# Two heads on separate row halves of the matmul array, and row maxima over 1024 keys at a time

### Which function is being tuned?

```python
# layer 0: 16 heads of 16, T = 1024 keys (written for any T)
scores = jnp.einsum('bhqd,bhkd->bhqk', q, k) * attn_scale[0]
same_block = idx[:, None] // CHUNK == idx[None, :] // CHUNK      # CHUNK = 64
mask = (idx[None, :] > idx[:, None]) & same_block
scores = jnp.where(mask[None, None], -jnp.inf, scores)
w = jax.nn.softmax(scores, axis=-1)
out = jnp.einsum('bhqk,bhkd->bhqd', w, v)
...
# layer 1: 8 heads of 32
attn = jnp.einsum('bhqd,bhkd->bhqk', q, k) * scale
attn = jax.nn.softmax(attn, axis=-1)
attn_out = jnp.einsum('bhqk,bhkd->bhqd', attn, v)
```

### What does the change do?

In the first attention a stack takes 48 rows (49 with the row of the maxima), and the two sides of a pair lie on rows 0 to 48 and 64 to 112 of one tile. Each product uses the row half of its side. The order of steps goes side 0, side 0, side 1, side 1, and the max products run in an order with the other side beside it for the most part. The mask is added by two products of 64 columns with 64 rows each. In both attentions two halves of 512 keys fill a pair of adjacent banks, one `reduce_max` reads all 1024, and `psA` is a ring of two such pairs; the joining `tensor_tensor` goes away. The row of the maxima is written by two DMAs in the first attention, and GpSimd no longer sets the query slots.

```diff
-        q_slot, k_slot = ([sb_in(r0, f"{n}_slot{s}", [P, 2, T], F32R) for s in range(Pairs.SLOTS)] for n in "qk")
+        q_slot, k_slot = ([sb_in(r0, f"{n}_slot{s}", [P, T], F32R) for s in range(Pairs.SLOTS)] for n in "qk")
...
     def head_of(self, step):
-        return step // QUAD, step % QUAD // 2, step % 2
+        return step // QUAD, step % 2, step % QUAD // 2
...
     def max_of(self, i):
-        return item // (2 * NT), item % (2 * NT) // 2, item % 2
+        return i // 2 % 2, i // 4, i % 2
...
-                        dve.wait_ge(max_ps.sem, max_ps.at(k + 1))
-                        if r < s0.MAXES:
-                            ins = dve.reduce_max(maxes[:, p % 2, r:r + 1], item_bank(k), AX.X)
+                        dve.wait_ge(max_ps.sem, max_ps.at(n + 1))
+                        if i < s0.HALVES:
+                            side, t, _ = s0.max_of(i)
+                            ins = dve.reduce_max(maxes[:, p % 2, side * NT + t:side * NT + t + 1], max_banks(n)[:, :], AX.X)
...
-                        if r == s0.MAXES - 1:
-                            dve.wait_ge(max_taken.sem, max_taken.at(k + 1))
-                            m = maxes[:, p % 2, :].rearrange("p (c h) -> p c h", h=2)
-                            joined.on(dve.tensor_tensor(max_joined[:, :], m[:, :, 0], m[:, :, 1], ALU.max))
...
+                def add_mask(bank, mask, side, last):
+                    r = s0.rows(side, s0.SIDE_ROWS)
+                    for b in range(2):
+                        ins = mm(bank[:, b * P // 2:(b + 1) * P // 2], shift_ident[r, (1 - b) * P // 2:(1 - b) * P // 2 + P], mask[r, r], False, last and b == 1)
+                    return ins
...
-                        if k >= s0.RING:
-                            pe.wait_ge(max_taken.sem, max_taken.at(k - s0.RING + 1))
+                        if n >= 2 and i % 2 == 0:
+                            pe.wait_ge(max_taken.sem, max_taken.at(n - 1))
...
-                            ins = mm(item_bank(k), q_slot[slot][0:s0.MAX_ROW, side, t * P:(t + 1) * P],
-                                     k_slot[slot][0:s0.MAX_ROW, side, half_cols(half)], True, not here)
+                            ins = mm(max_banks(n)[:, half_cols(half)], q_slot[slot][r, t * P:(t + 1) * P], k_slot[slot][r, half_cols(half)], True, not here)
                             if here:
-                                ins = mm(item_bank(k)[:, c:c + P], ident_b[:], mask_qk[:], False, True)
+                                ins = add_mask(max_banks(n)[:, t * P:(t + 1) * P], mask_qk, side, True)
...
-                    ins = mm(bank, k_slot[slot][0:s0.MAX_ROW + 1, side, kt * P:(kt + 1) * P],
-                             q_slot[slot][0:s0.MAX_ROW + 1, side, half_cols(half)], True, not here)
+                    r = s0.rows(side, s0.PARTS + 1)
+                    ins = mm(bank, k_slot[slot][r, kt * P:(kt + 1) * P], q_slot[slot][r, half_cols(half)], True, not here)
...
-                            ins = dve.reduce_max(maxes_e[:, p % 2, r:r + 1], expert_item_bank(k), AX.X)
+                            ins = dve.reduce_max(maxes_e[:, p % 2, side * NE + t:side * NE + t + 1], max_banks(n)[:, :], AX.X)
```

More of the change, by code:

```diff
@@ L69, with key, maxes_of, halves_by @@
     SLOTS = 3
-    MAX_ROW = 96
+    SIDE_ROWS = P // 2
+    PARTS = 3 * HD0
     STEPS = 2 * 2 * NT
-    MAXES = 2 * NT * 2
-    ITEMS = MAXES + 1
-    RING = 4
+    HALVES = 2 * NT * 2
     START = 6
     LEAD = 14
-    TURN_DELAY = 5
+    TURN_DELAY = 4
     Q_PARTS, K_PARTS = "HHL", "HLH"
+    def key(self, pair, i):
+        if i < self.HALVES:
+            return pair * self.HALVES + i
+        return (pair + 1) * self.HALVES + (self.TURN_DELAY if pair else 0) - 0.5
     def stream(self):
-        late = lambda p, i: (p, i + self.TURN_DELAY + 0.5) if p and i == self.MAXES else (p, i)
-        return sorted(((p, i) for p in range(self.PAIRS) for i in range(self.ITEMS)), key=lambda pi: late(*pi)[0] * self.MAXES + late(*pi)[1])
-    def items_by(self, pair, step):
+        return sorted(((p, i) for p in range(self.PAIRS) for i in range(self.HALVES + 1)), key=lambda pi: self.key(*pi))
+    def maxes_of(self, stream):
+        taken, at = -1, []
+        for _, i in stream:
+            taken += i % 2 == 0
+            at.append(taken)
+        return at
+    def halves_by(self, pair, step):
         lead = self.START + (self.LEAD - self.START) * (step + 1) // self.STEPS if pair == 0 else self.LEAD
-        return min(self.ITEMS * self.PAIRS, self.ITEMS * (pair + 1) + lead + self.ITEMS * (step + 1) // self.STEPS)
-    def max_of(self, item):
-        return item // (2 * NT), item % (2 * NT) // 2, item % 2
+        upto = self.HALVES * (pair + 1) + lead + step + 1
+        return sum(self.key(p, i) < upto for p in range(self.PAIRS) for i in range(self.HALVES + 1))
+    def max_of(self, i):
+        return i // 2 % 2, i // 4, i % 2
     def head_of(self, step):
-        return step // QUAD, step % QUAD // 2, step % 2
+        return step // QUAD, step % 2, step % QUAD // 2
     def group_of(self, pair, half, side):
         return 2 * (half ^ (pair % 2)) + side
+    def rows(self, side, n):
+        return slice(self.SIDE_ROWS * side, self.SIDE_ROWS * side + n)
 class ExpertPairs:
@@ L109 @@
     STEPS = 2 * NT
-    MAXES = 2 * NE * 2
-    ITEMS = MAXES + 1
-    RING = 4
+    HALVES = 2 * NE * 2
     START = 6
-    LEAD = 9
-    TURN_DELAY = 3
+    LEAD = 10
+    TURN_DELAY = 4
     PROBS = 4
@@ L118, with max_of @@
     Q_PARTS, K_PARTS = "HHL", "HLH"
+    key = Pairs.key
     stream = Pairs.stream
-    items_by = Pairs.items_by
-    def max_of(self, item):
-        return item // (2 * NE), item % (2 * NE) // 2, item % 2
+    maxes_of = Pairs.maxes_of
+    halves_by = Pairs.halves_by
+    def max_of(self, i):
+        return i // (2 * NE), i % (2 * NE) // 2, i % 2
     def head(self, pair, side):
@@ L158, in build @@
         mask_kq = sb("mask_kq", [P, P], BF16)
-        ident_b = sb("ident_b", [P, P], BF16)
+        shift_ident = sb("shift_ident", [P, 3 * P // 2], BF16)
         ones = sb("ones", [P, CS])
@@ L319, in build @@
         STREAM = s0.stream()
+        MAX_AT = s0.maxes_of(STREAM)
         proj_ps, high, low = sig("proj_ps"), sig("high"), sig("low")
@@ L346, in build @@
         STREAM_E = se.stream()
+        MAX_AT_E = se.maxes_of(STREAM_E)
         e_keys_ps, e_queries_ps, e_high, e_low = sig("e_keys_ps"), sig("e_queries_ps"), sig("e_high"), sig("e_low")
@@ L445, in pair_proj_bank, with max_banks @@
             return psO[:, half_cols(half)] if name == "q" else psB[half][:, :]
-        def item_bank(k):
-            return psA[k % s0.RING // 2][:, half_cols(k % 2)]
+        def max_banks(n):
+            return psA[n % 2]
         FOUR_BANKS = (s0.PAIRS - 2) * s0.STEPS + 26
@@ L556, in pair_stacks @@
                                 for i in (i for i, part in enumerate(parts) if part == level):
-                                    pair_in[p][side].on(sp.dma_start(stack[i * HD0:(i + 1) * HD0, side, :].bitcast(F32),
+                                    pair_in[p][side].on(sp.dma_start(stack[s0.SIDE_ROWS * side + i * HD0:s0.SIDE_ROWS * side + (i + 1) * HD0, :].bitcast(F32),
                                                                      HL[name + level][src:src + HD0, :].bitcast(F32)))
                 def pair_row(p):
-                    sp.wait_ge(max_taken.sem, max_taken.at(STREAM.index((p, s0.MAXES)) + 1))
-                    row_in.on(sp.dma_start(q_slot[p % s0.SLOTS][s0.MAX_ROW:s0.MAX_ROW + 1, :, :].rearrange("o s (t p) -> o (s t) p", p=P).bitcast(F32),
-                                           max_row[p % 2][:].bitcast(F32)))
+                    sp.wait_ge(max_taken.sem, max_taken.at(MAX_AT[STREAM.index((p, s0.HALVES))] + 1))
+                    for side in range(2):
+                        at = s0.SIDE_ROWS * side + s0.PARTS
+                        row_in.on(sp.dma_start(q_slot[p % s0.SLOTS][at:at + 1, :].rearrange("o (t p) -> o t p", p=P).bitcast(F32),
+                                               max_row[p % 2][side * NT:(side + 1) * NT, :].bitcast(F32)))
                 for p in range(s0.SLOTS):
@@ L663, in _ @@
                     rstd_of(LN_FIRST[h], halves[h])
-                for dst, src in ((mask_qk, "mask_qk"), (mask_kq, "mask_kq"), (ident_b, "ident")):
+                own(pool.memset(shift_ident[:], 0.0))
+                for dst, src in ((mask_qk, "mask_qk"), (mask_kq, "mask_kq")):
                     in_masks.on(pool.dma_start(dst[:], a[src]))
+                for side in range(2):
+                    r = s0.rows(side, s0.SIDE_ROWS)
+                    in_masks.on(pool.dma_start(shift_ident[r, P // 2:P], a["ident"][r, r]))
                 done(const_set, pool.memset(ones[:], 1.0))
@@ L985, in _, with take_maxes @@
                 taken = [0]
[L987 to L991, removed]
-                        dve.wait_ge(max_ps.sem, max_ps.at(k + 1))
-                        if r < s0.MAXES:
```

(112 more changed lines are left out.)

41 lines of the change are left out of this document (18 added, 23 removed).

### Where does the old version spend its time?

One profiled execution on the slowest core, in us unless ns is written; L12 is line 12 of the kernel. 1 busy time (PEld: TensorE's weight loads), 2 busy tenths in 40 slices (PEclk: granted clock), 3 DMA queues, 4 the chain that ended last, 5 costly groups with the idle time before them and its releaser, 6 DMA issues.

```text
span 622.0 us, 6777 instructions; the slowest of 8 cores (607.7 to 622.0 us)
## 1 busy us (share of the span) xinstructions
PE 552.4 (89%) x2448; PEld 297.1 (48%) x2448; DVE 433.1 (70%) x737; ACT 266.3 (43%) x452; POOL 158.1 (25%) x135
## 2 busy tenths in 40 slices
PE   3799999999999799989988796788987669899996
PEld 3455444444444344444465464564744454444432
DVE  3478999998898977743179999951396478755402
ACT  1211666666656366657602232213382042244452
POOL 3600012221161550030024269424011553000000
PEclk9998999999999799999998797979999776688887
DMA  7652402030202040031000000000001305330000
GB/s 213 186 101 48 141 1 52 2 52 1 52 2 51 1 103 17 1 127 62 1 0 1 0 1 1 0 1 1 1 0 58 77 2 135 93 77 1 1 25 9
DMA packets 16001, 26.39 MB, mean 42 GB/s; under 512 B 7872, under 2 KB 11232, under 8 KB 15584
## 3 DMA queue, kind: packets, MB, share of 16 engines
q1 hardware_dynamic: 15536, 25.86, 16.5%
q0 software_dynamic: 432, 0.10, 0.2%
HBM read 13.38 MB, written 1.57 MB: 24 GB/s over the span
## 4 chain that ended last, share of the span: by engine, by line
PE 64%; DVE 26%; issue 3%; DMA 3%; ACT 1%; POOL 1%; SPq 0%; POOLq 0%; DVEq 0%
PE psB L516 21%; PE psA L516 21%; PE psO L516 18%; DVE maxes L994 3%; DVE q_t L381 2%; DVE q_e L377 2%; DVE maxes_e L1282 2%; DVE q_e L376 2%; DVE mid L383 1%; DVE mid_max L370 1%; DMA wmod<-in_wmod 1%; DVE max_joined L1005 1%; DVE xn L1153 1%; DMA yT<-u_scratch 1%; DVE sp_l L1217 1%
## 5 line engine op out<-in xcount | busy, mean ns | idle before, releaser
L994 DVE TENSOR_REDUCE maxes<-psA 128x1 f32<-128x512 f32 x256 | 162.1, 679 | 26.8 <-PE psA L516 25.9
L837 ACT ACTIVATE probs<-psB 128x512 f32<-128x512 f32 x236 | 137.2, 597 | 91.5 <-PE psB L516 85.8
L516 PE MATMUL psA<-k_slot,q_slot 96*128 96x512 f32 x256 | 114.1, 468 | 4.6 <-DVE maxes L994 3.9
L516 PE MATMUL psB<-q_slot,k_slot 97*128 97x512 f32 x236 | 106.3, 457 | 0.6 <-ACT probs L837 0.5
L516 PEld LDWEIGHTS psA<-k_slot,q_slot 96*128 96x128 f32 x256 | 48.7, 195 | 49.6 <-DVE maxes L994 42.1
L516 PE MATMUL psO<-probs,v_mem 128*17 128x512 f32 x512 | 68.2, 605 | 0.3 <-ACT probs L837 0.3
L516 PEld LDWEIGHTS psB<-q_slot,k_slot 97*128 97x128 f32 x236 | 45.8, 196 | 19.0 <-ACT probs L837 16.1
L1282 DVE TENSOR_REDUCE maxes_e<-psA 128x1 f32<-128x512 f32 x64 | 40.1, 681 | 20.9 <-PE psA L516 20.9
L932 ACT ACTIVATE probs_e<-psB 128x512 f32<-128x512 f32 x56 | 31.3, 597 | 51.9 <-PE psB L516 51.9
L516 PE MATMUL psO<-probs_e,v_e 128*64 128x512 f32 x128 | 41.1, 728 | 0.0
L699 POOL TENSOR_TENSOR rden_wide<-rden,ones 128x512 f32<-128x512 f32 x8 | 8.4, 1048 | 116.7 <-DVE rden L1034 116.7
(11 more groups left out here) (278 smaller groups left out, 873.7 us busy)
## 6 DMA issues: line engine op xcount, KB each, us to landing
w_late<-in_w_late SPq DMA_DIRECT2D x1, 2816.0 KB, 10.0
k_slot<-split_kH SPq DMA_DIRECT2D x32, 64.0 KB, 2.3
q_slot<-split_qH SPq DMA_DIRECT2D x32, 64.0 KB, 2.3
k_e_slot<-split_e_kH SPq DMA_DIRECT2D x16, 128.0 KB, 2.3
wmod<-in_wmod SPq DMA_DIRECT2D x1, 1536.0 KB, 17.4
x<-in_x SPq DMA_DIRECT2D x4, 256.0 KB, 6.0
wmod<-in_wmod SPq DMA_DIRECT2D x1, 1024.0 KB, 13.9
k_slot<-split_kL SPq DMA_DIRECT2D x16, 64.0 KB, 2.3
```

The source lines that it names most:

```text
L516: return nc.tensor.matmul(o, l, r, start=first, stop=last, **kw)
L837: exp_done.on(act.activation(probs[group % 2][:, j, :], pair_bank(u)[1], ACT.Exp))
L994: ins = dve.reduce_max(maxes[:, p % 2, r:r + 1], item_bank(k), AX.X)
```

### How fast was the old version?

| what | value |
|---|---|
| device time, median of 3 runs | 618.95 us (613.99 to 619.08) |
| the profiled execution: time of its slowest core (span) | 622.0 us, cores from 607.7 us |
| PE busy | 552.4 us, 89% |
| DVE busy | 433.1 us, 70% |
| ACT busy | 266.3 us, 43% |
| POOL busy | 158.1 us, 25% |
| chain that ended last | PE 64%, DVE 26%, issue 3%, DMA 3% |
| weight load of a mask product | 98 ns mean |
| max reduction over 512 keys, experts | 64 times, 681 ns mean |

### What happened to the run time?

The edit cost 15.7% of the run time.

The changed kernel is slower: 712.89 us against 618.30 us, ratio 1.157 with a 95% interval of 1.149 to 1.165. The profiled execution's slowest core took 708.9 us, the one before 622.0 us. In some executions of either kernel the cores of one die have a lower clock than the others; the ratio leaves them out.

What follows compares the result with a forecast made beforehand. PE was taken as full in the first attention, with DVE the next bound; 19 us from 60 to 200 us, 5 us from 200 to 250 us and zero for the experts sum to 24 us, giving 595 us, range 580 to 615.

Steps and rivals of the forecast that it cites:

- a DVE that becomes the bound: First attention, 60 to 200 us: the gain stops at DVE, whose 129 us of work become 116.
- the same of the two row halves: First attention: row-half products overlap as value products do (eight in 0.98 us); eight score and max products cost some 1.6 us.
- about 2.6 us for a quad: First attention: PE's need for four steps with their value products and masks, where a quad took 3.63 us.
- 14% (140 us to 121): First attention, 60 to 200 us: with a few waits the 140 us become about 121, 19 us less.
- the exponentials and the ring: 200 to 250 us, mostly bound by PE: these take over with two bank pairs, so only 5 us gain counted.
- A smaller danger: PE, now with gaps, is granted a lower clock; no time and no chance of its own given.
- the joins and half of its reductions: First attention, DVE's saving: joins 5.8 us in 140, and 0.1 us for each of 71 reductions, 7 us.
- The attention over experts: Bound by PE on the same tiles as before, it loses only DVE time off the path: zero.
- The strongest way to a slower kernel: Row halves don't overlap; PE pays for some 250 additional mask products, about 0.1 us each: 640 us; slower by over 1%, 0.10.

### Why was the prediction wrong?

I predicted 595 us, 24 us faster, from a PE that overlaps two heads and a DVE that becomes the bound. It came out 94.6 us slower than the kernel before, 712.89 us. In what follows a pair is two heads, one on each row half, and a quad is four steps with their eight value products; a pair has eight quads.

The main cause is the granted clock of PE. In the first attention the slowest core of the changed kernel gets 0.50, the 1.2 GHz level, from 100 to 200 us and 0.52 on the mean from 100 to 240 us, where the kernel before gets 0.98; its eight cores get 0.52 to 0.74 there. Eight value products that the change doesn't touch take 1.84 instead of 0.98 us, and the exponentials of that attention stretch over 323.3 instead of 240.4 us: 82.9 of the 86.9 us between the two profiled spans. Some 13 of the 82.9 us aren't the clock's: they also came with the row halves undone. What lowers the clock is the change to products of 48 or 49 rows in 64-row tiles. With the row halves alone undone the clock was 0.91 to 0.96 on the eight cores from 100 to 240 us, and the kernel took 645.42 us. With 64-row tiles kept but both heads on the same rows, so that nothing overlaps, it took 785.62 us at 0.50 to 0.55, though PE was busy 139.08 of 140 us on its slowest core. With the row halves and the order of sides that goes with them put into the kernel before, it took 740.15 us at 0.50 to 0.55.

Step by step:

- The value products already overlap, and I expected the same of the two row halves. The overlap itself is there. In the timeline of the changed kernel, at full clock in the last pair, where `psB` takes the scores of one side and `psA` those of the other, two products start 0.01 us apart (in the quad from 128.4 us of the kernel before, neighbours of 512 columns start 0.23 us or more apart):

```profile
372.05 0.49 PE L530 MATMUL psB<-q_slot,k_slot 49*128 49x512 f32 x1
...
372.06 0.50 PE L530 MATMUL psA<-q_slot,k_slot 49*128 49x512 f32 x1
```

  The Trainium skill, "TensorE: Matmul & The Clock Gate", Part 3, says that products in different row groups run at the same time; the trace agrees.

- PE was to need about 2.6 us for a quad, so that DVE became the bound. This step failed even where the clock was full. On core 1 one whole pair ran at 1.00: it took 30.50 us, and the same pair took 29.96 us in the kernel before, also at 1.00. So at full clock the change gained nothing, where I had counted 14% (140 us to 121). PE worked 26.72 us of this pair instead of 29.92, 3.2 us less and not the 8 us that 2.6 instead of 3.63 us for each of eight quads would give. DVE worked 25.59 of the 30.50 us: neither is full. In a quad of 3.39 us the products alone make 2.7, near my 2.6; the rest is mainly the exponential of 0.61 us that the third score product waits for, since there are two score banks. Once in the pair, from 186.6 to 189.9 us, the chain of waits runs through the reductions of DVE, which hold the only two bank pairs. I had counted the exponentials and the ring only for 200 to 250 us; they hold from the start.

- "A smaller danger is that PE, now with gaps, is granted a lower clock." This was the decisive point, and I sized it at nothing and gave it the wrong reason. Not gaps: the kernel with both heads on the same rows has PE busy for 99% of the stretch from 100 to 240 us and on its slowest core never leaves 0.50 in it. The Trainium skill, "TensorE: Matmul & The Clock Gate", Part 1, says that the gate goes by how busy PE has been recently. Here the busy time of the profile doesn't tell the level: 139.08 of 140 us at 0.50 with half-height tiles, 131.29 of 140 us at 0.94 with full height. And with 256 full-height products added to the changed kernel its eight cores got 0.76 to 0.89 in that stretch instead of 0.52 to 0.74, although the kernel became slower as a whole, 758.87 us.

- DVE was to lose the joins and half of its reductions. Right in kind: 1218 ns for 1024 keys against 2 x 676 for two halves. It was worth nothing here, since DVE then sat idle for 63.5 of 140 us before these reductions, nearly all of it waiting for PE.

- The attention over experts was to lose only DVE time off the path, worth zero. It cost 4.2 us: from its first to its last exponential it is 70.4 us instead of 66.2, on core 0 of either kernel and both at 1.00 for the last 60 us. There PE waits 5.7 us for the maxima in the ring of two bank pairs, and waited 2.3 us for them and their join in the ring of four banks. With the row halves undone it is 70.5 us, so this comes with the merged maxima and their ring.

- The strongest way to a slower kernel was to be that the row halves don't overlap, 640 us. Right side, wrong mechanism, and too small by 73 us.

- The rest of the change, without the row halves, was not free either: 645.42 us, 1.041 times the kernel before (1.032 to 1.051). There the exponentials of the first attention begin 8.4 us later and last 13.0 us longer, with PE waiting 11.3 instead of 3.9 us for the maxima in the ring of two bank pairs. With the new order of sides and the two DMAs alone they begin 6.3 us later and last as long as before; 3.9 us of that is PE waiting for the stack of side 1. That kernel took 647.34 us, part of it at a clock of 0.81 that it was granted more often, why is open; its core that had 0.99 in the first attention took 616.6 us, and the fastest core of the kernel before 607.7.

What stays open besides: how the granted clock follows from the rows of the products, and whether the height of the tile or the number of rows used counts. Half-height products don't always bring the lower level: the changed kernel had 1.00 from 350 to 400 us, and its core 1 had 0.98 from 160 to 220 us. A run with score products at full height and max products at half took 877.03 us at 0.50, but its changes of height slowed PE by themselves.

### What carries over to other kernels?

Before putting small contractions on row halves of the array, ask what clock PE will get: zero rows that fill a 128-row tile were worth 140 us here (645.42 against 785.62 us, the second mask product included), and with them PE had 0.91 to 0.96 of the 2.4 GHz instead of 0.50 to 0.55. Look at the granted clock first in every window; here the untouched value products nearly doubled their time, 0.98 to 1.84 us, because the clock had moved and not their work. And count the chain through the engines and the banks between them, here the two score banks with the exponential and the two bank pairs with the reduction, before shortening one engine: at full clock PE's 3.2 us less in a pair turned into waiting.

### What did the runs show that I had not expected?

- A PE busy 139.08 of 140 us from 100 to 240 us stayed at the lower clock level from 80 to 380 us. Only the rows of its score and max products, and the mask in two products, set it apart from a kernel at 0.94.
- Two cores running the same program in the same execution took 665.6 and 708.9 us, and the longer time went with the lower granted clock (0.855 and 0.772 on the mean).
- At the same full clock a pair of heads took 30.50 us with the row halves and 29.96 us without, although PE worked 3.2 us less.
- Alternating 64-row and 128-row products costs about 0.29 us for each change at the lower level (starts 0.72 us apart against 0.43). The Trainium skill, "TensorEngine Tiling (Array Packing)", Key Properties, says that a change of the tiling mode drains the engine; the longer distance between starts fits that.
